# A graph network's one-hot and attribute scratch in DRAM laid out by group of cells instead of by part and partition

### What is the reference?

```python
# gate stage: one pass over all edges
msg = gate * h[dst] * (cw * mj)[:, None]
agg = segment_sum(msg, src); tot = clip(segment_sum(mj, src), 1e-8)
h = _ln(h + agg / tot[:, None], gn, bn)
for i in range(4):                       # attention layers, each over all edges
    Q = _ln(h @ Wq[i], gq[i], bq[i]); K = _ln(h @ Wk[i], gk[i], bk[i])
    score = (Q[src] * K[dst]).sum(-1) + 0.1 * (edge_attr * Q[src][:, :40]).sum(-1) + logm[dst]
    es = exp(minimum(score - segment_max(score, src)[src], 20.0))
    alpha = es / (segment_sum(es, src)[src] + 1e-10)
    aggi = segment_sum(alpha[:, None] * (h[dst] @ Wm[i]), src)
    z = concatenate([h, aggi]) @ Wu[i]
    h = _ln(h + where(z > 0, z, 0.01 * z), go[i], bo[i])
# then x + h, layer norm, and five steps h = 0.2 * A_norm @ h + 0.8 * x on the same edges
```

### What was edited?

The scratch OHD of the one-hots is laid out as (row, group, partition, part, cells) instead of (row, part, partition, group, cells), and ATT of the attributes as (row, group, partition, ...) instead of (row, partition, group, ...). A store of one group's one-hots, which had three runs of 896 bytes per partition (one a part), now has one of 2,688 bytes, and consecutive partitions follow each other in DRAM; a store of attributes has the same runs of 1,372 bytes, now side by side. A load of several groups, which had one run per partition in DRAM (2,688 or 3,584 bytes of a one-hot part, 4,116 or 5,488 bytes of attributes), now has one of 896 or 1,372 bytes for each group and partition. The bytes moved, the number of DMA instructions, their order and their semaphores stay as they were; so do the tiles in SBUF. The adjacency scratch ADJ is not touched.

```diff
-    OHD = nc.dram_tensor("one_hots", (NB, 3, P, NG, GC * P // 4), F32)
-    ATT = nc.dram_tensor("attributes", (NB, P, NG, GC * XW), F32)
+    OHD = nc.dram_tensor("one_hots", (NB, NG, P, 3 * GC * P // 4), F32)
+    ATT = nc.dram_tensor("attributes", (NB, NG, P, GC * XW), F32)
@@ gate pass, SyncE
-                            e.dma_start(ATT[sl(b - 1), :, sl(g), :].rearrange("o p q w -> (o p) (q w)"),
+                            e.dma_start(ATT[sl(b - 1), g, :, :].rearrange("o p w -> (o p) w"),
                                         att[:, g].rearrange("p c w -> p (c w)")).then_inc(hots_stored[g].sem, 16)
                             of_row(dst_taken, g + 1, back=1)
-                            e.dma_start(OHD[sl(b - 1), :, :, sl(g), :].rearrange("o k p q w -> p (o k) (q w)"),
-                                        hots[:, g].rearrange("p k c e -> p k (c e)").bitcast(F32)).then_inc(hots_stored[g].sem, 16)
+                            e.dma_start(OHD[sl(b - 1), g, :, :].rearrange("o p w -> (o p) w"),
+                                        hots[:, g].rearrange("p k c e -> p (k c e)").bitcast(F32)).then_inc(hots_stored[g].sem, 16)
@@ attention pass, SyncE
             def load_recs(r, h):
                 g0, g1 = half[h][0], half[h][-1] + 1
-                e.dma_start(recs[:, g0:g1].rearrange("p g c w -> p (g c w)"),
-                            ATT[at_row(r), :, g0:g1, :].rearrange("o p g w -> (o p) (g w)")).then_inc(recs_in[h].sem, 16)
+                e.dma_start(recs[:, g0:g1].rearrange("p g c w -> p g (c w)"),
+                            ATT[at_row(r), g0:g1, :, :].rearrange("o g p w -> p (o g) w")).then_inc(recs_in[h].sem, 16)
 
             def load_hots(r, to, part, done, groups=range(NG)):
                 g0, g1 = groups[0], groups[-1] + 1
-                e.dma_start(to[:, g0:g1].rearrange("p g c e -> p (g c e)").bitcast(F32),
-                            OHD[at_row(r), part, :, g0:g1, :].rearrange("o p g w -> (o p) (g w)")).then_inc(done, 16)
+                e.dma_start(to[:, g0:g1].rearrange("p g c e -> p g (c e)").bitcast(F32),
+                            OHD[at_row(r), g0:g1, :, part * GC * P // 4:(part + 1) * GC * P // 4].rearrange("o g p w -> p (o g) w")).then_inc(done, 16)
```

### What does the profiler show before the change?

How to read it: one execution, slowest core, us unless ns; L and a number is a source line. 1 busy time by engine, 2 the same in 40 slices (tenths; PEclk the granted TensorE clock), 3 DMA queues, 4 the chain that set the end, 5 groups by cost and what they waited for, 6 DMA issues and landing times. The chain is left out here.

```text
span 10086.8 us, 356563 instructions
## 1 busy us (share of the span) xinstructions
PE 7925.4 (79%) x148724; PEld 7301.7 (72%) x148724; DVE 6237.6 (62%) x15995; ACT 5142.4 (51%) x15184; POOL 6052.1 (60%) x7484
## 2 busy tenths in 40 slices
PE   6566666666547777777759996999799979997999
PEld 6455555555446666666649996999699969996999
DVE  6455555555456666666667776777677767775111
ACT  0122222222147777777737775777577757774000
POOL 0577777777725555555538874878477847783000
PEclk9677777777679999999969997999799969997999
DMA  8421212212134444444426662666266626663655
GB/s 353 160 47 44 48 42 48 47 44 48 31 105 162 155 161 164 155 158 164 154 89 219 219 216 92 221 217 219 97 217 217 220 90 217 214 220 141 258 241 216
DMA packets 691298, 1545.33 MB, mean 153 GB/s; under 512 B 152061, under 2 KB 455461, under 8 KB 672540
## 3 DMA queue, kind: packets, MB, share of 16 engines
q1 hardware_dynamic: 587283, 1446.12, 41.7%
q0 software_dynamic: 102400, 76.26, 3.7%
HBM read 1102.83 MB, written 417.48 MB: 151 GB/s over the span
## 5 line engine op out<-in xcount | busy, mean ns | idle before, releaser
L772 POOL DMA_INDIRECT edge_records<-rec_out,slot_i x1600 | 1933.3, 1208 | 820.9 <-issue 820.9
L1767 ACT ACTIVATE vals<-carry_h,weight 128x49 f32<-128x49 f32 x9604 | 2320.6, 326 | 6.4
L1604 PE MATMUL psum<-TT,hd_t 128*128 128x97 bf16 x28812 | 1522.0, 209 | 130.0 <-DMA hs_t<-one_hots 101.0
L1604 PEld LDWEIGHTS psum<-TT,hd_t 128*128 128x128 fp8e4 x28812 | 1361.0, 98 | 144.2 <-issue 141.8
L1812 POOL TENSOR_TENSOR vals<-vals 128x343 f32<-128x343 f32 x1372 | 1041.9, 759 | 92.9
L715 ACT COPY one_bsT<-psum 49x500 f32<-49x500 f32 x400 | 207.9, 568 | 1650.0 <-PE psum L698 1650.0
L1807 POOL TENSOR_TENSOR vals<-vals 128x343 f32<-128x343 f32 x1372 | 1042.2, 760 | 4.7 <-ACT vals L1767 4.7
L1607 PE MATMUL psum<-ts,hs_t 128*128 128x49 bf16 x28812 | 977.8, 185 | 30.8 <-issue 29.6
L694 PE MATMUL psum<-ident,key 125*125 125x125 bf16 x1600 | 351.8, 308 | 816.8 <-DVE base L746 759.0
L1672 DVE SCALAR_TENSOR_TENSOR xks<-recs,psum 128x343 f32<-128x343 f32 x1372 | 697.0, 508 | 434.2 <-PE psum L1607 424.5
L694 PEld LDWEIGHTS psum<-ident,key 125*125 125x125 bf16 x1600 | 321.0, 216 | 844.4 <-issue 844.4
(11 more groups left out here) (336 smaller groups left out, 17910.2 us busy)
## 6 DMA issues: line engine op xcount, KB each, us to landing
AJ<-adjacency SPq DMA_DIRECT2D x35, 5488.0 KB, 16.8
recs<-attributes SPq DMA_DIRECT2D x196, 686.0 KB, 5.7
hs<-one_hots SPq DMA_DIRECT2D x392, 336.0 KB, 3.0
one_hots<-hots SPq DMA_DIRECT2D x343, 336.0 KB, 5.9
edge_records<-HA SPq DMA_DIRECT2D x49, 2278.5 KB, 49.1
recs_g<-edge_records SPq DMA_DIRECT2D x49, 2278.5 KB, 10.1
recs<-attributes SPq DMA_DIRECT2D x196, 514.5 KB, 3.6
hd_t<-one_hots SPq DMA_DIRECT2D x196, 448.0 KB, 4.4
```

Of the source, the lines that this page charges most:

```text
L772: e.indirect_dma_start(REC[:, :], bass.IndirectOffsetOnAxis(ap=slot_i[:, i % 4, s:s + 1], axis=0), rec_out[:, (i // 2) % 4, s, i % 2, :], ...
L1604: e.matmul(D(g, c), hd_t[:, p, g, c, :], TD[:, k, g * GC + c, :], start=k == 0, stop=k == 2)
L1767: last = e.activation(vals[:, c, 0, :], carry_h[:, par(back), c, :], ACT.Copy, scale=weight[:, par(back), c:c + 1])
```

### What were the times without the change?

| | before |
|---|---|
| median of 3 runs | 10084.18 us (10078.12 to 10088.58) |
| the profiled execution | 10088.58 us, span 10086.8 us |
| PE busy in the span | 79% |
| VectorE, ScalarE, GpSimd busy | 62%, 51%, 60% |
| SyncE's DMA queue: packets, bytes, share of 16 engines | 587283, 1446.12 MB, 41.7% |
| packets under 2 KB, of 691298 in all | 455461 |

### What was predicted before the run?

The prediction took neither pass to be short of transfer time, with PE busy 93 of 100 us in attention, and expected load latency to show. It summed 10084 + 20 + 4 = 10108 us, range 10074 to 10190.

### Did it help?

Run time went up by 0.78%.

| | before | after |
|---|---|---|
| median | 10079.23 us (6 runs, 10073.5 to 10088.58) | 10159.06 us (6 runs, 10145.61 to 10166.86) |
| ratio after to before | | 1.0078, 95% interval 1.0065 to 1.0091 |
| span of the profiled execution | 10086.8 us | 10156.1 us |
| packets of SyncE's queue | 587283 | 976147 |

What follows compares the result with a forecast made beforehand.

Steps and rivals of the forecast that it cites:

- the direction: Whole kernel: slower, by the forecast of 10108 us; chances 0.07 faster, 0.44 within 0.2%, 0.49 slower.
- later landings of the loads: Attention rows and layer starts: loads in shorter runs land later, adding 20 us and 4 us to 10084 us.
- neither pass is short of transfer bandwidth: Gate and attention passes: DMA engines busy 48% and 65%, PE 76% and 93%, so transfer time is not short.
- the stores in longer runs bring next to nothing: Gate pass: a one-hot store goes from 384 packets to 128, yet faster stores gain next to nothing.
- the bandwidth holds within 10%: Attention loads: packet size hardly shows, 329 against 323 GB/s at full share, so bandwidth holds, with 10% allowed.
- the last load of the source hots loses its slack: Last hs load of an attention row: 0.4 us later landing uses up the slack, 0.1 us exposed in 196 rows, 20 us.
- the four layer starts add about 1 us each: Starts of the four layers: they wait for their first loads and add about 1 us each, 4 us in the sum.

### Why the prediction had the direction and the wrong mechanism

The change stores edge one-hots and attributes in DRAM group by group. The prediction forecast 10108 us (10074 to 10190), 24 us more than before, from later landings of the loads; measured was 10159.06 us against 10079.23, 80 us or 0.78% slower. The direction held and the time lies in the range, but by luck: the term that makes up nearly all of the 80 us was missing from the sum, and the waits that it was made of grew by 4.6 us.

**Main cause.** The attention passes load the scratch in runs of 896 and 1,372 bytes in place of 2,688 to 5,488, 3,712 packets a row in place of 1,280. TensorE's own instructions come over the same DMA engines, in packets of 16,384 bytes, one for 256 instructions or some 5.2 us of its work. Behind the short runs they come late more often: TensorE's idle time without a named releaser went from 137.0 to 166.3 us, in gaps that mostly lie a multiple of 256 instructions apart (172 of 222 distances after are within 3 of one). The granted clock fell to its lower level for 3.4 us at a time 37 times in place of 17, in 26 of the 37 at the end of a gap of over 1 us. Behind one such gap TensorE began 48 matmuls in 3.12 us busy (15 per us), and 199 in 7.5 us (27 per us) once the clock was back. Counted from the start of one matmul to the start of the next, the attention rows lost 39.3 us more in stalls (34.0 of it at gaps without a named releaser) and 29.5 us more at the low clock, together the 68.8 us that they grew by.

**What shows it.** With the old order of the scratch and the old stores, and only a pad of 64 bytes that breaks the loads into the same short runs, the kernel took 10164.24 us against 10100.56 (1.0067), with gaps of 167.5 us. So neither the order in DRAM nor the longer stores are needed for it. With the one-hots alone by group the ratio was 1.0051, with the attributes alone 1.0019: both halves pay, and the larger one more. With the loads of the unchanged kernel cut to 16 of 128 partitions from the third row of each pass on, 0.7 us of the 137.0 us of gaps was left, and the kernel took 9862.72 us (0.9767). There an instruction packet started 0.53 us, on the mean, after TensorE had begun the block ahead of it; in the kernel before it was 2.40 us and in the changed one 2.49, and nearly all gaps ended 1.2 to 1.6 us after the end of such a packet (179 of 199 before, 193 of 226 after). So the data traffic delays the instruction packets. Where in the DMA engines they wait, and whether the number of short packets or the bytes moved in them sets the delay, no run shows.

The page "Runtime: NRT & Kernel Launch" of the Trainium skill, section "Instruction fetch mechanics", says that instructions are refilled in 16 KiB blocks of 256 instructions over a DMA queue of the sequencer's own; the trace agrees, with 668 packets of 16,384 bytes for 171,511 TensorE instructions in the attention rows. The same section calls the cost of crossing a block boundary "mostly hidden"; here 137.0 us of it was not hidden before the change and 166.3 us after, and the measurement decides. By the page "DMA: Bandwidth & Descriptors" of the Trainium skill, section "Queues, rings and completion order", each DMA engine takes turns between the queues that have work, and finishes a whole packet of one (typically about 9 to 17 descriptors) before it goes to the next, which would let data stand ahead of a fetch; the traces show the delay of 1.9 us and not the turns.

Point by point:

- That neither pass is short of transfer bandwidth was right: the DMA share in the attention passes went from 0.67 to 0.71, and from 0.48 to 0.46 in the gate pass. That so little would come of it did not follow.
- That the stores in longer runs bring next to nothing was right for the time; the gate pass began 34,102 and 34,076 matmuls in the same 2,160 us. The stores did not land faster, though: one-hots 7.6 us in place of 5.9. In either kernel at most 1.5 us of waits fell on a store of this scratch.
- That the bandwidth holds within 10% was right, with the share up by 0.04 at 2% less work done.
- That the last load of the source hots loses its slack, 0.1 us in each of 196 rows or 20 us: this step failed. The landings did grow by 0.2 to 0.3 us, but the waits for these loads went from 5.7 to 6.4 us. The slack read from issue, median landing and first use was enough.
- That the four layer starts add about 1 us each: the waits for the source hots at them grew by 0.3 us each (79.6 to 80.7 us for the four); another 2.8 us came from short waits inside the rows. The term of 4 us was small either way.
- The missing term was in view: TensorE was busy 93 of 100 us with no wait worth naming for transfers, and 137.0 us of its idle time stood as "issue" in the waits. The sum had no term for idle time without a releaser; it depended on the data traffic.

### What carries over to other kernels?

Where TensorE runs short matmuls back to back, sum its idle time that has no named releaser and count the instructions between such gaps; if they come a multiple of one block apart (256 instructions here) and end with an instruction packet, its instruction stream competes with the data transfers, and short runs cost time even where neither bandwidth nor latency of the data does. Price such stalls from the start of one matmul to the start of the next: the recorded gaps of the kernel before sum to 163.9 us in the rows, the stalls to 216.3. Give the long contiguous runs to the side that moves beside the densest TensorE work (here the loads, done four times) and leave the short ones to the side with slack (the stores, done once). Look at the granted clock too: here the dips added 29.5 us to 39.3 us of stalls.

### What did the runs show of the hardware?

- Cutting the attention loads to an eighth made the kernel 2.3% faster although TensorE's named waits for them fell only from 106.7 to 89.3 us: the stalls in the rows, from start to start, went from 216.3 to 17.9 us.
- An instruction packet of TensorE (16,384 bytes, 256 instructions) started 0.53 us after TensorE had begun the block ahead of it when the DMA engines were busy 19% in the rows, and 2.40 us after when they were busy 67%. Gaps at the end of a block came where it started late: in the kernel before, behind 92 of 122 packets that started over 3.5 us after, and behind 1 of 253 that started up to 2 us after.
- The short packets cost the DMA engines little: by the packet records of the attention passes, 896 bytes took 47.6 ns on average after, 2,688 bytes 143.8 ns and 3,584 bytes 146.5 ns before, so three short ones took as long as one of 2,688 bytes (142.8 ns) and four took 190.4 ns in place of 146.5. A row used 0.71 x 18.18 = 12.9 us of all 16 engines in place of 0.67 x 17.82 = 11.9 us.
- The stores landed later after the change: one-hots 7.6 us in place of 5.9, attributes 9.1 in place of 5.6, at a lower DMA share. With the old order and a pad they took 5.8 and 5.5 us, with only the one-hots by group 7.5 and 8.6, with only the attributes by group 6.0 and 6.2. So most of it comes with the one-hot stores in runs of 2,688 bytes, for the attributes' stores too, which keep their runs of 1,372 bytes. Why was not tried.
